# Expert weights loaded piece by piece, the root behind eight copies, and edge columns divided anew in a graph transformer layer

## The chip, the cores and the metric

The kernel runs on one core of a Trainium2 chip. The metric is the device time of one execution in microseconds (us), as the median of several runs. Before the change it is 1330.76 us (three runs, 1330.42 to 1331.67). One more execution was taken with the hardware profiler; all durations below come from it.

## The reference

There are 3125 nodes with 256 features, 53125 edges sorted by destination, and 8 experts. Everything is float32.

```python
xn = layernorm(x)
x = x + gnn(xn, W, src, dst, edge_weight) + mix(xn, Wqkv, Wout, gamma)
x = x + ffn(layernorm(x), router_w, w1, w2, w3)

def gnn(x, W, edge_row, edge_col, edge_val):     # edge_row = src, edge_col = dst
    support = x @ W
    return segment_sum(support[edge_col] * edge_val[:, None], edge_row)

def mix(x, Wqkv, Wout, gamma):                   # linear attention, 8 heads of 32
    q, k, v = heads(x @ Wqkv)
    q, k = softmax(q, axis=-1) * SCALE, softmax(k, axis=nodes)
    return layernorm_gamma(merge((k.T @ v) applied to q) @ Wout, gamma)

def ffn(x, router_w, w1, w2, w3):                # top 2 of 8 experts, hidden size 682
    gates = normalised top 2 of softmax(x @ router_w.T)
    y[e] = (silu(x @ w1[e].T) * (x @ w3[e].T)) @ w2[e].T
    return sum over e of gates[:, e] * y[e]
```

## The kernel before

The nodes are held as 125 partitions by 25 tiles. The edges come as 125 partitions by 425 columns, and the kernel sorts them by node tile itself. It cuts the 425 columns into four groups (`GC`, L36). Of each group it ranks the edges by tile, which gives every edge a chunk and a lane (a chunk is 128 edges of one tile; short tiles leave lanes empty, and `GN` is the number of chunks that always suffices). It then places each column's edges into their slots by one matmul per column in TensorE (`place`, L899): the left operand is a one-hot of the lane, the right one a one-hot of the chunk times the edge's number and times its weight. A group has `GN` chunks, before 104, 128, 136 and 144, together 512 (`CO` are the sums). `decode` (L1373) turns the placed numbers into indices for the gathers, and the source rows of a group can be gathered from then on.

**The edge loop** (L1016 on TensorE, L1448 on VectorE, L768 on ScalarE) runs over 64 turns of 8 chunks. Each chunk is gathered by GpSimd with an indirect DMA (L583) into a ring of 16 buffers; GpSimd runs ahead of the sums by at most these 16. ScalarE weighs the one-hot of the rows (L702), TensorE sums the chunk into PSUM (L946), and VectorE adds the sum to the tile's rows (L1539). Once per turn, at its second chunk, VectorE makes the next turn's one-hots (`rows_hot`, L1389). The order on each engine is written out by hand, with all other work between the chunks:

- While the chunks of one group are summed, the columns of the next group are placed. VectorE makes the one-hots of up to 4 columns per batch (`columns_hot`, L1340 and L1342), ScalarE multiplies them (`pay`, L683 and L686), TensorE places them 6 chunks later. `KTURNS` (L52) says over which turns a group's columns are spread: before, 106 columns over turns 0 to 10, 114 over 13 to 26, 123 over 29 to 42. `decode` of group g stands at the last chunk of turn `KTURNS[g][1]`, and the group's first gather is chunk `CO[g]`, at turn `TO[g]`.
- Groups 2 and 3 are ranked in the loop, two groups ahead, in five steps at the turns of `RANK_AT` (L53): mask (L1201), scan (L1206) and count, base, select (L1237), and then reduce (L1242) with the slots (L1255 to L1257).
- From turn `A_K` on TensorE projects k, from `A_V` on v and q, and multiplies k with v. In turn `A_MASK` the product is masked, and from `A_MIX` on q is transposed and mixed (L998, L1011, `use_mix` L1432). These turns count from `TO[2]` and `TO[3]`: before, `A_K` 28, `A_V` 44, `A_MASK` 51, `A_MIX` 53, `A_STD` 60.

Group 0 is ranked and placed ahead of the loop, in batches of 8 columns (`EARLY`), with a third VectorE operation (L1349) in place of half of ScalarE's; after the first three batches VectorE ranks group 1 there. That ranking waits for two matmuls that stand at place 11 of TensorE's loop over the support matrix.

**The router.** After the loop VectorE adds the mixed rows to x (L1445, `x1_added`), takes the statistics (L1547) and hands ScalarE the variance for its root (`var_ready` 3, L808); with the root VectorE normalises (L1555). Beside it TensorE transposes the tiles in 13 groups (L1076), ScalarE copies each (L802, recorded at its helper's line L643), and TensorE multiplies them with the router's weights (L1086). ScalarE's order has 4 copies (`BEFORE` is 2), then the root, then the other 9. VectorE waits for all logits at L1566. Then come the choice of experts and the placing of 56 blocks of 128 slots, sorted by expert (L1100), and at its end `pairs_placed`.

**The expert loop** runs over the 56 blocks. GpSimd gathers the block's normalised rows (`take`, L590), TensorE transposes them (L1116, `xt_psum`), multiplies them with the expert's weights (L1124), transposes the gated rows (L1132) and multiplies them down (L1139), and GpSimd adds the rows to the output (L599). TensorE waits for `expert_loaded` ahead of L1124.

**The weights** lie in `arena`, 8 experts one behind the other. What the edge loop needs lies in the same tile: experts 2 to 4 have their place free once `ctx_ready` is 1 (turn 51), experts 0 and 1 once q is projected, and experts 5 to 7 once the pairs are placed. SyncE's queue issues them in that order, six transfers each (L507, L510).

Of the kernel before, what the change touches and what calls it, by code (L numbers as in the profile page):

```python
# [6 lines left out]
def gps_layer_program(nc, x, src, dst, edge_weight, w_gnn, w_qkv, w_out, gamma, w_router, w_up, w_down,  # L7
# [16 lines left out]
    DC = D // L  # L24
    HEADS, DH = 8, 32
    HPC = L // DH
    XP = w_router.shape[1]
    H = w_up.shape[3] // 2
    HB = H // 2
    HC = -(-H // L)  # L30
# [2 lines left out]
    ROUND = 1.5 * 2.0 ** 23  # L33

    GU = 8
    GC = (82, 106, 114, 123)  # L36
    NG = len(GC)
    GN = tuple((P * n + T * (L - 1)) // L for n in GC)
    GO = tuple(sum(GC[:g]) for g in range(NG + 1))
# [3 lines left out]
    TO = tuple(c // GU for c in CO)  # L43
# [6 lines left out]
    KR = (24, 14, 14, 14)  # L50
    EARLY_RING = KH * KB // KE
    KTURNS = (None, (TO[0], TO[1] - 2), (TO[1], TO[2] - 2), (TO[2], TO[3] - 3))  # L52
    RANK_AT = (None, None, tuple(range(2, 12, 2)), tuple(range(TO[1] + 1, TO[2] - 2, 3)))  # L53
    A_K, A_V = TO[2] - 1, TO[3] - 2
    BANKS = ((0, 1, 3, 4, 5), (0, 1, 3, 4), (0, 1, 2))
    NBLK = (2 * N + XP * (L - 1)) // L
# [1 line left out]
    WCUT = 2  # L58
# [41 lines left out]
    A_MIX = A_MASK + 2  # L100
# [30 lines left out]
    with ctx:  # L131
# [23 lines left out]
        arena = sb("arena", [L, XP * EB])  # L155
# [179 lines left out]
        s_wload = [sem(f"s_wload{e}") for e in range(XP)]  # L335
# [136 lines left out]
        @block.sync  # L472
        def _(sp):
            sp.dma_start(src_i, src.rearrange("(p c) -> p c", c=C)).then_inc(s_src, 16)
            def load_x(g):
                cols = slice(g * GB * D, (g + 1) * GB * D)
                sp.dma_start(accf[0:SPLIT, cols], x_rows[0:SPLIT, cols]).then_inc(s_x[g], 16)
                sp.dma_start(accf[SPLIT:P, cols], x_rows[SPLIT:P, cols]).then_inc(s_x[g], 16)

            load_x(0)  # L480
            load_x(2)
            load_x(4)
            sp.dma_start(wgt, edge_weight.rearrange("(p c) -> p c", c=C)).then_inc(s_wgt, 16)

            wq = w_qkv.rearrange("(c p) n -> p c n", p=L)
            sp.dma_start(wqkvg[:, :, D:2 * D], wq[:, :, 2 * D:3 * D]).then_inc(s_w2, 16)
            sp.dma_start(wqkvg[:, :, 2 * D:4 * D], wq[:, :, 0:2 * D]).then_inc(s_w2, 16)
            sp.dma_start(wout_sb, w_out.rearrange("(c p) n -> p c n", p=L)).then_inc(s_w2, 16)
            sp.dma_start(wr_sb, w_router.rearrange("(c p) n -> p c n", p=L)).then_inc(s_w2, 16)
            sp.dma_start(gamma_sb, gamma).then_inc(s_w2, 16)  # L490

            for g in range(T // GB):
                sp.wait_ge(support_ready, -(-GB * (g + 1) // 2))
                cols = slice(g * GB * D, (g + 1) * GB * D)
                sp.dma_start(support_rows[0:SPLIT, cols], normf[0:SPLIT, cols]).then_inc(s_support_out, 16)
                sp.dma_start(support_rows[SPLIT:P, cols], normf[SPLIT:P, cols]).then_inc(s_support_out, 16)

            sp.wait_ge(zeros_ready, 1)
            sp.dma_start(x_out[N:N + L, :], zeros[:, 0:D]).then_inc(s_zfill, 16)


            def load_expert(e):
                n, m = 2 * H // WCUT, HC * D // WCUT
                for c in range(DC):
                    for h in range(WCUT):
                        to = e * EB + c * 2 * H + h * n
                        sp.dma_start(arena[:, to:to + n], w_up[:, e, c, h * n:(h + 1) * n]).then_inc(s_wload[e], 16)  # L507
                for h in range(WCUT):
                    to = e * EB + DC * 2 * H + h * m
                    sp.dma_start(arena[:, to:to + m],  # L510
                                 w_down[:, e, h * HC // WCUT:(h + 1) * HC // WCUT, :].rearrange("p c n -> p (c n)"))\
                        .then_inc(s_wload[e], 16)

            def loaded(e):
                sp.wait_ge(s_wload[e], 16 * (DC + 1) * WCUT)
                sp.sem_inc(expert_loaded, 1)

            sp.wait_ge(ctx_ready, 1)
            load_expert(2)
            load_expert(3)  # L520
            load_expert(4)
            sp.wait_ge(q_psum, PAIRS)
            load_expert(0)
            load_expert(1)
            loaded(0)
            loaded(1)


            sp.wait_ge(x1_added, T)
            sp.dma_start(out_rows[0:SPLIT], accf[0:SPLIT]).then_inc(x1_out, 16)  # L530
            sp.dma_start(out_rows[SPLIT:P], accf[SPLIT:P]).then_inc(x1_out, 16)
            for g in range(T // GB):
                sp.wait_ge(norm_ready, GB * (g + 1))
                cols = slice(g * GB * D, (g + 1) * GB * D)
                sp.dma_start(norm_rows[0:SPLIT, cols], normf[0:SPLIT, cols]).then_inc(norm_out, 16)
                sp.dma_start(norm_rows[SPLIT:P, cols], normf[SPLIT:P, cols]).then_inc(norm_out, 16)
            for e in range(2, 5):
                loaded(e)
            sp.wait_ge(pairs_placed, 1)
            for e in range(5, XP):  # L540
                load_expert(e)
            for e in range(5, XP):
                loaded(e)

            sp.wait_ge(y_added, 16 * NBLK)
# [93 lines left out]
        def _(act):  # L639
# [161 lines left out]
                n = tiles * DC  # L801
                copy(rxT[:, k, 0:n, :], ps[:, 4 + k, 0:n * P].rearrange("p (c n) -> p c n", n=P)).then_inc(rT_ready, 1)  # L802

            BEFORE = 2
            for g in range(2 * BEFORE):
                router_copy(g, g % 2, RP)
            act.wait_ge(var_ready, 3)
# [900 lines left out]
```

## Time and profile before

| what | value |
|---|---|
| median of the runs | 1330.76 us |
| profiled execution | 1326.25 us |
| its span, first to last instruction | 1324.5 us |
| TensorE busy | 1122.6 us (85%) |
| VectorE busy | 753.2 us (57%) |
| ScalarE busy | 579.6 us (44%) |
| GpSimd busy | 666.0 us (50%) |
| mean granted TensorE clock | 0.932 of full |
| DMA | 115.12 MB, mean 87 GB/s |

The profiled execution is one of its own, and its time is a little under the median. The span leaves out what lies around the program. Busy shares are averages over stages that have different limits, so they say little alone; a stage is read from what its engines wait for. In the rows, PE is TensorE's matmul, PEld its weight load, DVE VectorE, ACT ScalarE, POOL GpSimd and SP SyncE. A row's idle time in brackets is that of its engine just before it, with the one that ended it.

### The profile page before, as it was taken

The numbers are of one execution on the slowest core, as the hardware profiler recorded it, in microseconds if no ns is written. First come the engines' busy times: TensorE is split into PE (matmuls) and PEld (weight loads), VectorE is DVE, ScalarE is ACT, GpSimd is POOL, SyncE is SP. The second block draws the span as 40 slices with busy tenths as digits, with TensorE's granted clock in tenths as the row PEclk, the third lists the DMA queues.
The fourth block names the chain that finished last, engine by engine and source line by source line (L and its number), as shares of the span: only waits on it lengthen the run. The fifth ranks groups of instructions, "written<-read, shape, count | busy, mean of one in ns | idle before, by whom it ended". The sixth has DMA issues, their size and how long they took to land.

```text
span 1324.5 us, 18926 instructions
## 1 busy us (share of the span) xinstructions
PE 1122.6 (85%) x4902; PEld 870.9 (66%) x4903; DVE 753.2 (57%) x1416; ACT 579.6 (44%) x1684; POOL 666.0 (50%) x764
## 2 busy tenths in 40 slices
PE   0888687868878999699677766599999999999996
PEld 0785576646646887588556446467777777777774
DVE  7896888887886888946776776412222222222221
ACT  1846688568865888644323412411121112111121
POOL 0006777777777777777657710323333333333332
PEclk9997899888998999999979965799999999999999
DMA  6202334533356333363763353422212112212221
GB/s 160 78 24 84 105 107 94 106 107 106 96 95 116 108 105 107 102 109 106 261 236 100 100 118 104 152 80 33 35 32 36 32 32 32 32 32 32 35 32 20
DMA packets 46797, 115.12 MB, mean 87 GB/s; under 512 B 11588, under 2 KB 20152, under 8 KB 46603
## 3 DMA queue, kind: packets, MB, share of 16 engines
q0 software_dynamic: 35328, 81.83, 27.5%
q1 hardware_dynamic: 10690, 30.73, 6.9%
q10 hardware_dynamic: 710, 1.75, 0.6%
q8 instruction: 29, 0.48, 0.2%
q14 instruction: 40, 0.33, 0.1%
HBM read 97.20 MB, written 17.07 MB: 86 GB/s over the span
## 4 chain that ended last, share of the span: by engine, by line
PE 67%; DVE 18%; issue 7%; ACT 4%; DMA 2%; DVEq 1%; POOL 0%; POOLq 0%; ACTq 0%
PE ps L1124 20%; PE ps L946 12%; PE ps L1139 11%; PE ps L911 8%; PE ps L952 4%; DVE state L1539 4%; PE ps L1132 3%; DVE arena L1342 2%; PE ps L1011 2%; DVE arena L1206 1%; PE ps L895 1%; DVE arena L1340 1%; PE ps L1100 1%; PE ps L1086 1%; ACT state L702 1%
## 5 line engine op out<-in xcount | busy, mean ns | idle before, releaser
L583 POOL DMA_INDIRECT state<-support_table,work x512 | 489.2, 955 | 274.9 <-DVE work L1379 103.2
L946 PE MATMUL ps<-state 128*125 128x256 f32 x1024 | 312.9, 414 | 73.5 <-DVE state L1539 34.1
L946 PEld LDWEIGHTS ps<-state 128*125 128x125 f32 x1024 | 191.3, 200 | 150.8 <-issue 73.0
L1539 DVE TENSOR_TENSOR state<-state,ps 125x256 f32 x512 | 213.8, 418 | 132.7 <-PE ps L946 90.0
L1124 PE MATMUL ps<-arena,work 128*128 x896 | 268.7, 452 | 0.8 <-ACT work L643 0.7
L911 PE MATMUL ps<-arena 125*128 125x272 f32 (+3 forms) x850 | 230.7, 395 | 5.8 <-ACT arena L683 3.4
L1124 PEld LDWEIGHTS ps<-arena,work 128*128 128x128 f32 x896 | 166.4, 191 | 78.9 <-issue 3.1
L702 ACT ACTIVATE state<-state,work 128x125 f32<-128x125 f32 x512 | 162.8, 386 | 112.9 <-DVE state L1389 112.9
L1636 DVE TENSOR_TENSOR work<-ps,work 128x682 f32<-128x682 f32 x56 | 48.6, 868 | 287.1 <-ACT work L830 287.1
L683 ACT ACTIVATE arena<-arena 125x136 f32<-125x136 f32 (+3 forms) x425 | 159.4, 391 | 101.9 <-DVE arena L1342 101.6
L911 PEld LDWEIGHTS ps<-arena 125*128 125x128 f32 x850 | 164.7, 197 | 34.9 <-issue 9.6
L1139 PE MATMUL ps<-arena,work 128*128 x672 | 154.4, 379 | 0.8 <-ACT work L643 0.8
L643 ACT COPY work<-ps 128x256 f32<-128x256 f32 (+3 forms) x125 | 60.6, 485 | 183.1 <-PE ps L1132 137.2
L830 ACT ACTIVATE work<-ps 128x682 f32<-128x682 f32 x56 | 41.5, 740 | 226.7 <-PE ps L1124 226.7
L686 ACT ACTIVATE arena<-arena 125x144 f32<-125x144 f32 (+2 forms) x343 | 134.9, 393 | 0.0
L1139 PEld LDWEIGHTS ps<-arena,work 128*128 128x128 f32 x672 | 123.4, 190 | 15.7 <-issue 1.1
L599 POOL DMA_INDIRECT x_out<-work,stage_dest x56 | 89.7, 1601 | 48.1 <-POOL stage_dest L598 48.1
L598 POOL COPY stage_dest<-small 128x1 int32 (+1 forms) x56 | 10.2, 182 | 197.3 <-DVE work L1648 195.0
L1340 DVE TENSOR_TENSOR arena<-ps,arena 125x384 f32<-125x384 f32 (+3 forms) x113 | 74.4, 659 | 14.9 <-DVE state L1539 8.3
L590 POOL DMA_INDIRECT state<-norm_table,stage_token x56 | 56.6, 1011 | 46.1 <-POOL stage_token L589 44.3
L952 PE MATMUL ps<-arena 128*125 128x256 f32 x300 | 75.7, 396 | 3.0 <-ACT arena L643 3.0
L1389 DVE TENSOR_TENSOR state<-ps,work 128x1000 f32<-128x1000 f32 x64 | 76.8, 1199 | 2.3
(210 smaller groups left out, 972.8 us busy)
## 6 DMA issues: line engine op xcount, KB each, us to landing
arena<-in_w_up SPq DMA_DIRECT2D x32, 341.0 KB, 9.8
state<-support_table,work POOLq DMA_INDIRECT x512, 2.8
arena<-in_w_down SPq DMA_DIRECT2D x16, 384.0 KB, 11.6
support_table<-state SPq DMA_DIRECT2D x5, 560.0 KB
x_out<-state SPq DMA_DIRECT2D x1, 2800.0 KB
norm_table<-state SPq DMA_DIRECT2D x5, 560.0 KB
state<-in_x SPq DMA_DIRECT2D x3, 560.0 KB
state<-in_x ACTq DMA_DIRECT2D x2, 560.0 KB
```

The costliest lines, as they stand in the source:

```text
L583: pool.indirect_dma_start(out=gbuf[:, n % RG, :], out_offset=None, in_=support_table, in_offset=bass.IndirectOffsetOnAxis(ap=gidx[:, n:n + ...
L599: pool.indirect_dma_start(out=x_out, out_offset=bass.IndirectOffsetOnAxis(ap=stage_dest[k][:], axis=0), in_=Y[k], in_offset=None, compute_ ...
L683: act.activation(payload[:, 2 * k * N_g:(2 * k + 1) * N_g], hot, ACT.Copy, scale=number[:, c:c + 1]).then_inc(number_paid, 1)
L686: act.activation(payload[:, (2 * k + 1) * N_g:(2 * k + 2) * N_g], hot, ACT.Copy, scale=wgt[:, c:c + 1]).then_inc(weight_paid, 1)
L702: act.activation(hot, hot, ACT.Copy, scale=edge_w[:, n:n + 1]).then_inc(onehot_ready, 1)
L911: pe.matmul(ps[:, B_PLACE, 0:2 * N_g], eq_row(b)[:, j, :], payload[:, 2 * k * N_g:2 * (k + 1) * N_g], start=False, stop=(c + 1 == GO[g + 1 ...
L946: pe.matmul(slot_ps(n), onehot[:, n % RG, :], gbuf[:, n % RG, :], start=True, stop=True)\
L952: mm = pe.matmul(ps[0:P, bank, t % 2 * D:(t % 2 + 1) * D], xnT[:, t, c, :], wqkvg[:, c, cols], start=(c == 0), stop=(c == DC - 1))
L1124: mm = pe.matmul(ps[:, n, 0:HB], XT[:, c, :], arena[:, bass.ds(e * EB + (c * 2 * H + n * HB), HB)], start=(c == 0), stop=(c == DC - 1))
L1139: mm = pe.matmul(ps[:, 7, 0:D], GT[:, c, :], arena[:, bass.ds(e * EB + (DC * 2 * H + c * D), D)], start=(c == 0), stop=(c == HC - 1))
L1340: v.tensor_tensor(eq_row(b), numbers_ps[0:P, 0:L].unsqueeze(1).broadcast_to([P, n, L]), lane_at[:, cols].unsqueeze(2).broadcast_to([P, n, ...
L1539: v.tensor_tensor(a, a, slot_ps(n), ALU.add).then_inc(chunk_added, 1)
```

## The change

The columns of the four groups become 73, 98, 123 and 131. With that `GN` is 96, 120, 144 and 152 (again 512 chunks), `TO` is 0, 12, 27, 45, 64, and the columns of groups 1 to 3 are spread over turns 0 to 9, 12 to 24 and 27 to 41. `A_K` becomes 26, `A_V` 43, `A_MASK` 50, `A_MIX` 52 and `A_STD` 59. The ranking of group 3 stands at turns 13, 16, 19, 22 and 25 (before 14, 17, 20, 23 and 26); the one of group 2 stays at 2, 4, 6, 8 and 10.

Experts 0 and 1 are issued piece by piece, one piece every 4 chunks, from chunk 416 of the sums on (`A_MIX` x 8). Experts 2 to 7 are all issued in the expert loop, after the first block's transposes, and each piece waits until the one before it has landed. `loaded(e)` follows behind each expert's last piece.

`BEFORE` becomes 4, so that 8 of the router's copies stand ahead of the root on ScalarE, and 5 behind it.

```diff
-    GC = (82, 106, 114, 123)
+    GC = (73, 98, 123, 131)
...
-    RANK_AT = (None, None, tuple(range(2, 12, 2)), tuple(range(TO[1] + 1, TO[2] - 2, 3)))
+    RANK_AT = (None, None, tuple(range(2, 12, 2)), tuple(range(TO[1] + 1, TO[2] - 1, 3)))
...
-            def load_expert(e):
+            def weight_parts(e):
                 n, m = 2 * H // WCUT, HC * D // WCUT
                 for c in range(DC):
                     for h in range(WCUT):
                         to = e * EB + c * 2 * H + h * n
-                        sp.dma_start(arena[:, to:to + n], w_up[:, e, c, h * n:(h + 1) * n]).then_inc(s_wload[e], 16)
+                        yield arena[:, to:to + n], w_up[:, e, c, h * n:(h + 1) * n]
...
+            PARTS = (DC + 1) * WCUT
...
             sp.wait_ge(ctx_ready, 1)
-            load_expert(2)
-            load_expert(3)
-            load_expert(4)
             sp.wait_ge(q_psum, PAIRS)
-            load_expert(0)
-            load_expert(1)
+            for e in range(2):
+                for i, (to, part) in enumerate(weight_parts(e)):
+                    sp.wait_ge(chunk_summed, A_MIX * GU + (e * PARTS + i) * GU // 2)
+                    sp.dma_start(to, part).then_inc(s_wload[e], 16)
             loaded(0)
             loaded(1)
...
-            for e in range(2, 5):
-                loaded(e)
             sp.wait_ge(pairs_placed, 1)
-            for e in range(5, XP):
-                load_expert(e)
-            for e in range(5, XP):
+            sp.wait_ge(xt_psum, 1)
+            for e in range(2, XP):
+                for i, (to, part) in enumerate(weight_parts(e)):
+                    if i >= 1:
+                        sp.wait_ge(s_wload[e], 16 * i)
+                    sp.dma_start(to, part).then_inc(s_wload[e], 16)
                 loaded(e)
...
-            BEFORE = 2
+            BEFORE = 4
             for g in range(2 * BEFORE):
                 router_copy(g, g % 2, RP)
             act.wait_ge(var_ready, 3)
```

## Rows read from the trace of the kernel before

**Rows 1.** The page: its head, and a row of its DMA issues (KB each, us to landing)

```profile
span 1324.5 us, 18926 instructions
...
state<-norm_table,stage_token POOLq DMA_INDIRECT x56, 2.8
```

**Rows 2.** Chain of waits (start us, us, what): a reduce, two blocks of the expert loop

```profile
379.10 5.44 DVE arena L1242
...
1294.08 4.59 PE ps L1124 x16
...
1302.14 4.59 PE ps L1124 x16
```

**Rows 3.** Timeline (start us, us, engine, line, op, tiles, count, idle before): gathers, and L1237

```profile
104.84 1.16 POOL L583 DMA_INDIRECT state<-support_table,work  x1 [101.34 <-DVE work L1379]
...
198.85 0.95 POOL L583 DMA_INDIRECT state<-support_table,work  x1 [0.30 <-PE ps L946]
...
200.23 3.13 DVE L1237 TENSOR_TENSOR arena<-arena 125x2850 f32<-125x2850 f32 x1
...
201.35 2.82 POOL L583 DMA_INDIRECT state<-support_table,work  x1 [0.30 <-issue]
...
238.55 0.94 POOL L583 DMA_INDIRECT state<-support_table,work  x1 [1.90 <-DVE work L1379]
...
766.63 0.95 POOL L583 DMA_INDIRECT state<-support_table,work  x1 [0.30 <-PE ps L946]
```

**Rows 4.** Windows (us, busy of each engine with instructions, PEclk, DMA share, GB/s): turn 53

```profile
642.00:657.30 15.30, 9.78 (x35) 6.93 (x34) 11.17 (x25) 4.59 (x11) 7.56 (x8) 0.89 0.98 344
```

**Rows 5.** Timeline of VectorE ahead of the loop: the awaited row, two batches of group 0

```profile
62.78 0.18 DVE L1268 TENSOR_SCALAR small<-ps 128x25 f32<-128x25 f32 x1 [4.68 <-PE ps L865]
...
79.23 1.22 DVE L1340 TENSOR_TENSOR arena<-ps,arena 125x1024 f32<-125x1024 f32 x1
...
82.43 1.22 DVE L1340 TENSOR_TENSOR arena<-ps,arena 125x1024 f32<-125x1024 f32 x1
```

**Rows 6.** Timeline of VectorE in group 1's stage: rows_hot, once per turn

```profile
283.80 1.20 DVE L1389 TENSOR_TENSOR state<-ps,work 128x1000 f32<-128x1000 f32 x1
...
301.70 1.20 DVE L1389 TENSOR_TENSOR state<-ps,work 128x1000 f32<-128x1000 f32 x1
309.45 1.20 DVE L1389 TENSOR_TENSOR state<-ps,work 128x1000 f32<-128x1000 f32 x1
318.06 1.20 DVE L1389 TENSOR_TENSOR state<-ps,work 128x1000 f32<-128x1000 f32 x1
331.40 1.20 DVE L1389 TENSOR_TENSOR state<-ps,work 128x1000 f32<-128x1000 f32 x1
339.43 1.20 DVE L1389 TENSOR_TENSOR state<-ps,work 128x1000 f32<-128x1000 f32 x1
```

**Rows 7.** Timelines of ScalarE, TensorE and VectorE in the router stage

```profile
781.32 0.58 ACT L643 COPY work<-ps 128x500 f32<-128x500 f32 x1 [2.03 <-PE ps L1076]
783.74 0.58 ACT L643 COPY work<-ps 128x500 f32<-128x500 f32 x1 [1.84 <-PE ps L1076]
795.55 0.22 ACT L808 ACTIVATE small<-small 125x25 f32<-125x25 f32 x1 [11.23 <-DVE small L1306]
...
796.34 1.84 PE L1086 MATMUL ps<-small,work 128*125 128x8 f32 x8 [7.81 <-ACT work L643]
...
799.15 0.58 ACT L643 COPY work<-ps 128x500 f32<-128x500 f32 x1 [2.39 <-PE ps L1076]
...
805.04 1.87 DVE L1555 TENSOR_SCALAR state<-state,small  x5 [0.23 <-issue]
815.54 0.37 DVE L1566 TENSOR_TENSOR work<-ps,small 125x200 f32<-125x200 f32 x1 [8.62 <-PE ps L1086]
```

**Rows 8.** Chain of waits: the first rows of the expert loop

```profile
848.94 6.45 DMA state<-norm_table,stage_token
```

**Rows 9.** The transfers of the up weights, by tile: 32 issues, time to landing

```profile
DMA to landing us min/median/max: 2.9/9.8/13.2
```

More of the change, by code:

```diff
@@ L506, in load_expert @@
                         to = e * EB + c * 2 * H + h * n
-                        sp.dma_start(arena[:, to:to + n], w_up[:, e, c, h * n:(h + 1) * n]).then_inc(s_wload[e], 16)
+                        yield arena[:, to:to + n], w_up[:, e, c, h * n:(h + 1) * n]
                 for h in range(WCUT):
                     to = e * EB + DC * 2 * H + h * m
-                    sp.dma_start(arena[:, to:to + m],
-                                 w_down[:, e, h * HC // WCUT:(h + 1) * HC // WCUT, :].rearrange("p c n -> p (c n)"))\
-                        .then_inc(s_wload[e], 16)
+                    yield (arena[:, to:to + m],
+                           w_down[:, e, h * HC // WCUT:(h + 1) * HC // WCUT, :].rearrange("p c n -> p (c n)"))
+            PARTS = (DC + 1) * WCUT
             def loaded(e):
-                sp.wait_ge(s_wload[e], 16 * (DC + 1) * WCUT)
+                sp.wait_ge(s_wload[e], 16 * PARTS)
                 sp.sem_inc(expert_loaded, 1)
             sp.wait_ge(ctx_ready, 1)
-            load_expert(2)
-            load_expert(3)
-            load_expert(4)
             sp.wait_ge(q_psum, PAIRS)
-            load_expert(0)
-            load_expert(1)
+            for e in range(2):
+                for i, (to, part) in enumerate(weight_parts(e)):
+                    sp.wait_ge(chunk_summed, A_MIX * GU + (e * PARTS + i) * GU // 2)
+                    sp.dma_start(to, part).then_inc(s_wload[e], 16)
             loaded(0)
```

## The prediction, made before the changed kernel had run

> **What bounds the kernel now.** I read the page first: a span of 1324.5 us in a profiled execution of 1326.25 us, 4.5 us under the median of 1330.76 [rows 1]. Then the chain of waits, which cuts the span into four stages. From 857 us to the end it is TensorE alone: one block of 128 token slots every 8.06 us, 1294.08 to 1302.14 [rows 2]. Nothing in the change touches those matmuls.
>
> The edge loop before it (104.84 to 776 us) looks mixed in the page, so I went to GpSimd's timeline. Each of the 512 gathers takes 0.95 us, and 0.30 us lie between two: 1.25 us each, 10.0 us per turn of eight, 640 us in all [rows 3]. First and last gather start 661.8 us apart, which is 511 x 1.25 = 638.8 plus 23.0 us of stalls. So the gathers are the bound, and other engines cost time only where they stall them. By differences between starts the stalls are: 0.2 at the start, 1.9 at gather 78, 1.6 at gather 104 (the first of group 1, waiting for L1379), 2.9 at gather 195, and 16.4 in turns 44 to 60. In turns 53 and 54 VectorE was busy 11.2 us of a turn of 15.3 us [rows 4].
>
> Ahead of the loop VectorE has the columns of group 0: eight every 3.20 us [rows 5]. Behind the loop, the router: TensorE waits 7.81 us for ScalarE, and VectorE 8.62 us for TensorE [rows 7]. Last, the first rows of the expert loop need 6.45 us to land [rows 8], against a median of 2.8 us [rows 1].
>
> **Start of the gathers: -6.0 us.** Group 0 has 73 columns instead of 82, N_g 96 instead of 104. Behind the waiting row at 62.78 VectorE did 82 - 24 = 58 columns, now 49. At 0.40 us per column (3.20/8) nine save 3.6; the two chunk operations of each column write 96 instead of 104 values, which takes about 0.14 us from each batch of 3.20, 0.9 for those six. Ranking group 1 handles 98 columns instead of 106: of about 9 us behind 62.78 that scale with it, 0.7. Ranking group 0 saves 0.7 ahead of the row at 62.78, and that wait of 4.68 us for TensorE moves with it, since TensorE's order there starts from the statistics behind that ranking. What VectorE saves between them (1.5 us) is swallowed by the same wait. Sum 5.9, and one place fewer at the tail (0.1). Bounds: 5.2 if x's arrival, and not the ranking, starts the statistics, 6.5 if the tail shortens more.
>
> **Group 1: 0.** At the hand-over, gather CO[1] waits for VectorE's decode. Reduce and decode now fall in one turn (chunks 83 and 87; before 83 and 95), but turn 10 loses its columns, and the gather waited for is 96 and not 104. VectorE's own clock, from the first gather: 112.4 us at chunk 81 before (217.2 - 104.8), 111.8 now (one batch of 0.95 less, 0.4 more for ranking 123 columns); 2.0 to the reduce at 113.8; reduce 5.4 (123 columns took 5.44 [rows 2]), slots 0.8, four additions 2.0, map 0.5, first three steps of decode and semaphore 1.1: 123.6. The gathers alone would be there at 120.2. So 3.4 us of stall, 3.7 before. Bounds -1.5 and +2.
>
> **Group 2: +5.6 us, the largest unknown.** Before, 114 columns lie over 14 turns, two batches a turn; now 123 over 13, three batches. A VectorE turn with two batches is 8.03 us (331.40 to 339.43), with three 8.60 (309.45 to 318.06) [rows 6]; with the wider N_g of 144 and ten columns in about half of the turns I take 8.72. Ranking group 3 adds to single turns: scan 17.91 - 8.03 = 9.9, base 13.35 - 8.03 = 5.3 [rows 6], mask and select about the length of L1237 each (3.1 us for 114 columns [rows 3]), 3.5; all 6.5% more for 131 columns, where they are not waiting: 23.2 in sum. From gather 96 (time zero), rows_hot of chunk 97 stands at 9.5; thirteen turns of 8.72 and 23.2 bring chunk 201 to 146.1; 2.2 to the reduce, 5.8 for it, 4.4 for what follows: 158.5. The gathers alone need 150. So a stall of 8.5 at gather 216 in all, where group 2 had 2.9 before, at gather 195: +5.6. The lag never reaches the 16 buffers (20 us), so nothing is added by the ring. Lower bound 0: if the 8.7 us in which VectorE stands idle inside the scan and base turns are taken up by the fuller turns. Upper bound +10: 9.05 us per turn, 4.4 more over thirteen.
>
> A rule stands against the larger late groups. The row shows gather 77 taking 2.82 us instead of 0.95 while L1237, a tensor_tensor with both inputs in SBUF, ran 3.13 us [rows 3]. The Trainium skill (SBUF, State Buffer, section "Who interferes with whom") says that VectorE's second input goes through the read port that it shares with GpSimd, but that a tensor_tensor left descriptor making alone in its probe. By that remark the two stalls have another cause and stay as they are; by the row they grow with L1237, at most 0.25 us each. The trace goes against the remark. In my sum both lie inside VectorE's time at each hand-over, so either way it stays.
>
> **Group 3 and the mixing: 0.** It begins with VectorE about 3 us later against the gathers, has 131 columns over 15 turns (8.73 each, before 8.79) and one more turn to catch up. From turn 44 on everything moves one turn forward as a whole, with its 16.4 us of stalls. Bounds -3 (the four k shifts no longer share the turn of decode) and +2. The last gather's landing (about 7 us) ends the loop in both.
>
> **Weights off the loop: 0.** In turns 53 and 54, 344 GB/s flow [rows 4], and gathers land in up to 9.5 us instead of 2.8, but the sums run 20 us and more behind them, so nothing waits for a landing. Experts 0 and 1 are now asked for every four chunks from chunk 416 to 460, under the same cover; without it each late landing would cost up to 6.7. SP has nothing queued behind these waits before x1_added at 775.8.
>
> **Router: -8.2 us.** Today copies 1 to 4 go every 2.42 us (781.32, 783.74), then ScalarE holds the fifth until the root, at 795.55; copy 7 comes at 799.15 [rows 7]. With eight ahead of the root, copy 7 is at 783.74 + 3 x 2.41 = 790.97, 8.2 earlier. Copy 8 ends at 793.96, 1.6 before the root's input: the root doesn't move; what waits behind it is copy 9 (due 795.8). VectorE's normalising ends at 806.91 [rows 7] and the logits would be there at 815.54 - 8.2 = 807.3, so TensorE is still last by 0.4. Bounds 6 (a copy late by one period, root with it) and 8.6.
>
> **First block: -3.6 us.** Experts 5 to 7 (18 transfers) are asked for just ahead of the first rows, which land in 6.45 us [rows 8]; now nothing is in flight until TensorE has transposed block 0. At 2.8 us [rows 1]: 3.6 less. Then SP sends 36 pieces, one at a time. The first need for expert 2 comes some 14 blocks (113 us) later. Bounds 2.5 and 6 (TensorE's first block keeps the upper clock that it loses at 851 us, 7.1 us instead of 4.6).
>
> **Sum** -6.0 + 0 + 5.6 + 0 - 8.2 - 3.6 = -12.2: 1314.0 against the profiled 1326.25, and 1318.6 against the median.
>
> **Rivals.** (1) VectorE keeps up in group 2, no added stall: 1313.0. For: those 8.7 us of idle time. Against: they follow TensorE's own wait for the scan. Chance 0.2. (2) The weights cost the loop: turns 53 and 54 are each 5.3 us over their 10. If that is theirs, 10.7 less: 1308. Against: VectorE is busy or waiting for its own chain there. 0.07. (3) The change doesn't do what it says in the router: x1_added, not the copies, holds the transposes, so copies 5 to 8 stay late. 1318.6 + 8.2 = 1326.8. Against: the last addition ends at 785.8. 0.04. (4) Slower: pieces one at a time arrive after TensorE wants them. Expert 7 is wanted after 49 blocks of 8.06, 395 us; 36 pieces must each land in under 11.0 us. Rows give 2.9 to 13.2 us, median 9.8 [rows 9], measured in bursts. At 13.2 they need 475, 80 late: 1399. From 11.3 on, more than the gain is gone. Against: alone, the first of a burst took 2.9. 0.05.
>
> To (4) the Trainium skill (DMA: Bandwidth & Descriptors, section "Anatomy of one DMA") adds that each transfer pays a fixed 2.0 us and then moves at 436 GB/s, so pieces in series lose speed. An estimate by it is 2.8 us per piece, some 100 us for 36, and the forecast would stand; the 2.9 of the row agrees.
>
> **Numbers.** Forecast 0.64, rivals 0.20, 0.07, 0.04, 0.05. Range 1310 to 1325: it holds the first rival and half of the forecast's bounds on either side, and leaves out (2), (3) and (4). A measurement of this kernel tells about 0.2% (2.7 us) from no change; faster 0.92, same 0.03 (the forecast's own tail and part of (3)), slower 0.05 from (4).
>
> **What would show it.** First gather at 98.8. Gather 96 waits for decode, about 3.4 in all; gather 216 waits 5 to 6, and gathers near 190 add 3 (no wait there: rival 1). Turns 52 to 59 still stall 16 us (about 6: rival 2). TensorE's 7.81 before L1086 and VectorE's 8.62 before L1566 nearly gone. First rows land in about 2.8. Block period 8.06 throughout; any wait of L1124 for a landing means rival 4. I am wrong if VectorE's turns in group 2 are well off 8.7.

## The result and the profile after

The changed kernel takes 1319.32 us (median of 6, 1318.23 to 1321.17) against 1330.29 us before: a ratio of 0.9924, interval 0.9913 to 0.9935, 11.0 us less. The forecast was 1318.6, the range 1310 to 1325. The total was met; four of its terms were not, and part of the agreement is luck, as the next table shows. Its last column is read from one profiled execution of each kernel.

| step | forecast | in the two profiles |
|---|---|---|
| first gather | -6.0 | -5.9 (104.84 to 98.96) |
| stalls up to the first gather of group 1, with it | 0 | +2.7 (3.7 to 6.4) |
| stalls up to the first gather of group 2, with it | +5.6 | +1.3 (2.9 to 4.2) |
| stalls behind it, nearly all in the mixing | 0 | +4.5 (16.4 to 20.9) |
| last gather to the additions (L1445) | 0 | +2.0 (9.2 to 11.2) |
| additions to the first rows' gather | -8.2 | -7.9 (73.1 to 65.2) |
| landing of the first rows | -3.6 | -3.7 (6.45 to 2.78) |
| first L1124 to the end | 0 | +0.4 (467.6 to 468.0) |
| sum | -12.2 | -6.6 (span 1324.5 to 1317.9) |

The spans differ by 6.6 us, the medians by 11.0. The profiled execution of before (1326.25 us) was 4.0 us under the median of its kernel, that of the changed kernel (1319.66) on it. Executions of before spread from 1325.8 to 1332.7 us, so one profile of each kernel can't size a term of 3 us in the edge loop. A stall is the time by which the start of a gather comes later than 1.25 us behind the one before it. It leaves out the 0.30 us that lie between any two gathers, which the idle time in a row's brackets holds.

The gathers on GpSimd's timeline of the changed kernel, with the first one, the two that wait for a decode, the two that L1238 (before L1237) stretches, and the last [rows 3]:

```profile
98.96 1.16 POOL L584 DMA_INDIRECT state<-support_table,work  x1 [95.46 <-DVE work L1380]
...
197.93 3.30 POOL L584 DMA_INDIRECT state<-support_table,work  x1 [0.30 <-issue]
...
225.28 0.99 POOL L584 DMA_INDIRECT state<-support_table,work  x1 [4.06 <-DVE work L1380]
...
342.80 3.33 POOL L584 DMA_INDIRECT state<-support_table,work  x1 [0.30 <-issue]
...
379.49 0.94 POOL L584 DMA_INDIRECT state<-support_table,work  x1 [2.10 <-DVE work L1380]
...
769.22 0.95 POOL L584 DMA_INDIRECT state<-support_table,work  x1 [0.30 <-issue]
```

First to last is 670.26 us, which is 511 x 1.25 = 638.75 and 31.5 of stalls (before 23.0). What was gained ahead of the loop is spent in it: the last gather starts at 769.22, 2.6 us later than before.

The router stage: ScalarE's eighth copy and the root, VectorE's last group of normalising, and the row that waited 8.62 us for TensorE [rows 7]:

```profile
797.97 0.57 ACT L644 COPY work<-ps 128x500 f32<-128x500 f32 x1 [1.84 <-PE ps L1077]
800.13 0.22 ACT L809 ACTIVATE small<-small 125x25 f32<-125x25 f32 x1 [1.59 <-DVE small L1307]
...
809.63 1.87 DVE L1556 TENSOR_SCALAR state<-state,small  x5 [0.24 <-issue]
811.94 0.37 DVE L1567 TENSOR_TENSOR work<-ps,small 125x200 f32<-125x200 f32 x1 [0.44 <-PE ps L1087]
```

ScalarE is idle 1.59 us between the copy and the root: the root didn't move, 19.74 us behind the start of the additions (before 19.73). VectorE's wait is 0.44 us, and no more than that is left to gain here from TensorE.

The first rows of the expert loop in the chain of waits [rows 8], the landings of the up weights by tile [rows 9], and all TensorE waits from 849 us to the end (first four lines):

```profile
845.56 2.78 DMA state<-norm_table,stage_token
```

```profile
DMA to landing us min/median/max: 2.8/3.1/4.0
```

```profile
PE ps L1133 <- DVE work L1637: 1.6, 1, 1.6
PE ps L1140 <- ACT work L644: 0.8, 1, 0.8
PE ps L1125 <- ACT work L644: 0.7, 1, 0.7
PE ps L1125 <- issue: 0.3, 1, 0.3
```

A piece alone lands in 3.1 us in the median, where 9.8 stood in bursts, and no matmul waits for one. Experts 2 to 7 are in by 966 us.

### The profile page after: what moved, and what is told of

It is laid out like the page before. It is cut to its first block, busy times and chain, and to the rows that moved or that the text cites. A ratio compares the mean times of both kernels' runs of the same rounds, so it can differ in the third digit from the quotient of the medians.

```text
span 1317.9 us, 18948 instructions
## 1 busy us (share of the span) xinstructions
PE 1127.5 (86%) x4902; PEld 872.2 (66%) x4903; DVE 752.6 (57%) x1429; ACT 584.2 (44%) x1693; POOL 665.9 (51%) x764
## 4 chain that ended last, share of the span: by engine, by line
PE 69%; DVE 17%; issue 7%; ACT 4%; DMA 2%; DVEq 1%; POOL 0%; POOLq 0%; ACTq 0%
PE ps L1125 20%; PE ps L947 12%; PE ps L1140 11%; PE ps L912 8%; DVE state L1540 5%; PE ps L953 5%; PE ps L1133 3%; DVE arena L1343 2%; PE ps L1012 2%; PE ps L1087 1%; PE ps L896 1%; DVE arena L1207 1%; PE ps L1101 1%; ACT arena L695 1%; DVE arena L1341 1%
## 5 line engine op out<-in xcount | busy, mean ns | idle before, releaser
L912 PE MATMUL ps<-arena 125*128 125x304 f32 (+3 forms) x850 | 238.6, 401 | 12.4 <-ACT arena L687 7.9
L684 ACT ACTIVATE arena<-arena 125x152 f32<-125x152 f32 (+3 forms) x425 | 160.8, 393 | 85.8 <-DVE arena L1343 84.8
L687 ACT ACTIVATE arena<-arena 125x152 f32<-125x152 f32 (+2 forms) x352 | 139.5, 396 | 0.0
L599 POOL COPY stage_dest<-small 128x1 int32 (+1 forms) x56 | 10.2, 182 | 197.3 <-DVE work L1649 195.3
L1341 DVE TENSOR_TENSOR arena<-ps,arena 125x384 f32<-125x384 f32 (+2 forms) x120 | 75.5, 629 | 14.2 <-DVE state L1540 7.6
```

The costliest lines, as they stand in the source:

```text
L684: act.activation(payload[:, 2 * k * N_g:(2 * k + 1) * N_g], hot, ACT.Copy, scale=number[:, c:c + 1]).then_inc(number_paid, 1)
L687: act.activation(payload[:, (2 * k + 1) * N_g:(2 * k + 2) * N_g], hot, ACT.Copy, scale=wgt[:, c:c + 1]).then_inc(weight_paid, 1)
L912: pe.matmul(ps[:, B_PLACE, 0:2 * N_g], eq_row(b)[:, j, :], payload[:, 2 * k * N_g:2 * (k + 1) * N_g], start=False, stop=(c + 1 == GO[g + 1 ...
L1341: v.tensor_tensor(eq_row(b), numbers_ps[0:P, 0:L].unsqueeze(1).broadcast_to([P, n, L]), lane_at[:, cols].unsqueeze(2).broadcast_to([P, n, ...
```

## The experiments

Times are medians. The first time behind "against", and each ratio, is to the kernel before, measured on the same chip beside the experiment. The changed kernel itself was not measured again beside the experiments, so a difference to its 1319.32 us is one between separate measurements, in which the kernel before took 1329.68 to 1331.35 us; where such a difference is small, the ratios to the kernel before are the safer measure. From an execution's profile I give the start of the first gather, the sum of stalls, the part of it behind chunk A_V x 8, which is chunk 344 in the changed kernel and 352 in the kernel before ("late stalls"), VectorE's lag (from the start of a chunk's gather to the end of its addition), and the time from the last gather to the additions ("tail").

**The three parts alone.** First the root:

```diff
-            BEFORE = 2
+            BEFORE = 4
```

> The kernel before with the root behind eight copies alone (BEFORE = 4). My theory: TensorE's 7.81 us ahead of L1086 goes, the logits are there 8.2 us earlier and nothing else moves: 8.2 us less than before, and from the start of L1445 to the first rows' gather 64.9 us instead of 73.1. Rival (the additions hold the transposes, the copies come late anyway): 0. Second rival (the eighth copy pushes the root): a gain of 6 or less, with the root's row later than 19.7 us after the start of L1445.

Measured: 1322.36 against 1329.69 (ratio 0.9941, 0.9924 to 0.9957), 7.3 us less. From the additions to the first rows' gather 64.4 us, the root at 19.74. The theory holds, and both rivals are out. With the loads still as before, the first rows landed in 7.24 us in this profile (before 6.45), so 0.8 us came back there.

The weights: the changed kernel with `GC`, `RANK_AT` and `BEFORE` of before.

> The kernel before with the weights' order alone. My theory: only the landing of the first rows changes, 6.45 to about 2.8 us: 3.7 us less; the stalls of the gathers in turns 44 to 60 stay at 16 us. Rival (the 10.7 MB of weights cost turns 53 and 54 their 5.3 us each): up to 10.7 us less besides, and those turns last 10 us. Rival on the other side (weights in the expert loop disturb it): the time from the first L1124 to the end is more than 1 us over the 467.6 us of before.

Measured: 1327.91 (0.9985, 0.9973 to 0.9998), 1.8 us less; the expected 3.7 lies just outside the interval (0.3 to 3.6). The rows land in 2.80 us, and the expert loop lasts 467.7. The profile shows late stalls of 22.5 us, not 16.4 and not fewer. The two turns with the masking, by VectorE's rows_hot, in the kernel before (10.7 MB of weights in flight) and in this one, where the first piece is issued at 674.2 us and these turns hold no weights:

```profile
640.63 1.20 DVE L1389 TENSOR_TENSOR state<-ps,work 128x1000 f32<-128x1000 f32 x1
657.71 1.20 DVE L1389 TENSOR_TENSOR state<-ps,work 128x1000 f32<-128x1000 f32 x1
672.71 1.20 DVE L1389 TENSOR_TENSOR state<-ps,work 128x1000 f32<-128x1000 f32 x1
```

```profile
643.05 1.20 DVE L1390 TENSOR_TENSOR state<-ps,work 128x1000 f32<-128x1000 f32 x1
660.62 1.20 DVE L1390 TENSOR_TENSOR state<-ps,work 128x1000 f32<-128x1000 f32 x1
675.63 1.20 DVE L1390 TENSOR_TENSOR state<-ps,work 128x1000 f32<-128x1000 f32 x1
```

17.08 and 15.00 us with the burst, 17.57 and 15.01 without: the traffic costs these turns nothing, and rival 2 of the prediction falls. Of the extra 6.1 us of stalls in this profile, 3.7 stand by gather 432, at 660.2 us and ahead of the first piece: VectorE's lag was already 15.9 us at chunk 360 (before 12.6). The other 2.4 come in a turn from 730 to 742 us that lasted 12.2 us at a mean granted clock of 0.86, where the three turns ahead of it lasted 10.5 at 1.00. Such a turn also stands in kernels without pieces (the root alone, the columns alone), and is taken up again under group 3 below.

The columns: the kernel before with `GC` and `RANK_AT` of the change.

> The kernel before with the columns divided 73, 98, 123, 131 alone (and RANK_AT with it). In the changed kernel's trace the first gather starts 5.9 us earlier, but the last one 2.6 us later, with 31.5 us of stalls against 23.0. Theory: these 8.5 us belong to the columns (VectorE and the width N_g), so here too the last gather starts 1 to 4 us later than before, and the whole is 2 to 6 us slower than before. Rival (the spread weights or the clock's chance cause them): stalls of 23 to 26 us and a whole that is 3 to 6 us faster than before.

Measured: 1330.02 (0.9996, 0.9983 to 1.0009), 0.3 us more, so 2 to 6 slower was too much, and the rival's 3 to 6 faster is out as well. First gather at 98.52, last at 767.92, stalls 30.7, of these 20.2 late. So the changed kernel's 31.5 us go with its columns: the kernels with the new columns, where nothing in the ranking or decode was edited besides, show 27.9, 30.7 and 31.5 us, those with the old ones 23.0, 24.4, 26.1, 26.6 and 29.1. The 23.0 of before is the lowest of them; against their mean of 25.8 the changed kernel has 5.7 us more and not 8.5. The columns win 6 us ahead of the loop and lose them in it.

Only the hold of experts 5 to 7, everything else as before:

```diff
+            sp.wait_ge(xt_psum, 1)
             for e in range(5, XP):
                 load_expert(e)
```

> The kernel before, with the loads of experts 5 to 7 held until the first block is transposed; experts 0 to 4 as before. Theory: this alone gives all that the weights' order gives, 3.7 us less by the first rows' landing. Rival (moving experts 2 to 4 out of the edge loop matters too): it gives 1 us or more less than the kernel with the weights' order alone.

Measured: 1326.44 (0.9971, 0.9959 to 0.9982), 3.3 us less, rows in 2.79 us, late stalls 16.4. One wait in SyncE's queue gives all that the weights' order gives, and the rival is out: moving experts 2 to 4 shows no gain.

**The parts against the whole.** The changed kernel with the loads of the last experiment:

> The changed kernel with the weights as before, but experts 5 to 7 held until the first block is transposed: the loads of experts 0 to 4 are back in the edge loop. Theory (the weights cost the edge loop nothing, whatever traffic they make): the same as the changed kernel within 2 us, about 1319, and turns of VectorE in the masking stage within 0.6 us of the same. Rival (spreading the loads is worth something in the loop): slower than 1322.

Measured: 1318.33 (four runs, 1315.20 to 1319.96), late stalls 17.5. No loss from having 10.7 MB in bursts in the edge loop again; the rival falls.

The changed kernel with the old columns:

```diff
-    GC = (73, 98, 123, 131)
+    GC = (82, 106, 114, 123)
```

> The changed kernel with the old columns 82, 106, 114, 123. Theory (the columns alone measured 0 +-1.7 us): within 2 us of the changed kernel, 1319 to 1321; first gather near 105, stalls of 23 to 29 us. Rival (the new columns are worth the 3 us that the three parts measured alone leave of the 11): 1322 or more.

Measured: 1317.60 (1316.23 to 1319.12), first gather at 106.25, stalls 26.1. The changed kernel's 1319.32 is, if anything, above it, but the intervals of the two ratios overlap: its new columns show no gain. The three parts alone add up to 7.3 + 1.8 - 0.3 = 8.8 us against 11.0 together; the intervals of the single ratios (1.7 to 2.2 us each way) cover that. The profiles name a part of the gap too: with the loads as before the first rows landed in 6.45 us in the kernel before, but in 7.24 with the root moved and in 7.79 with the new columns, and the hold takes that away.

**Where the lag comes from.** The changed kernel with another division:

```diff
-    GC = (73, 98, 123, 131)
+    GC = (73, 106, 123, 123)
-tuple(range(TO[1] + 1, TO[2] - 1, 3)))
+tuple(range(TO[1] + 1, TO[2] - 2, 3)))
```

> The changed kernel with the columns divided 73, 106, 123, 123: the start is as early, group 3 has 123 columns over 15 turns (8.2 instead of 8.73), and group 2 123 over 14 turns (8.8 instead of 9.46). Theory (the stalls behind turn 44 are the lag that VectorE brings out of group 3, beyond the ring): lag at A_V back to 12 or less, 16 to 18 us of stalls there instead of 20.9, total stalls 24 to 27, last gather near 764, and 1314 to 1316. Rival (the lag comes from the wider N_g or from the clock's chance): stalls stay at 20 to 22 and the time at 1318 to 1320.

Measured: 1314.68 (1311.87 to 1317.14), 4.6 us under the changed kernel; ratio to before 0.9886, 0.9859 to 0.9912, which just clears the changed kernel's 0.9913 to 0.9935. At chunk A_V x 8 VectorE's lag is 7.6 us (changed kernel 13.5, before 9.9), and the late stalls are 14.0 instead of 20.9. That part of the theory holds, though the size is one profile's: the two kernels with these columns at the end of this section show 18.8 and 17.3. Total stalls are 26.9, at the upper end, for a cost that I had not seen sits at gather 96:

```profile
230.36 0.94 POOL L584 DMA_INDIRECT state<-support_table,work  x1 [8.21 <-DVE work L1380]
```

With 106 columns over ten turns the decode of group 1 is late by 7.9 us.

Next, the reduce of group 2's ranking moved behind that decode, in the changed kernel:

```diff
-    RANK_AT = (None, None, tuple(range(2, 12, 2)), ...
+    RANK_AT = (None, None, (2, 4, 6, 8, 11), ...
```

> The changed kernel with the reduce of group 2's ranking one turn later, chunk 91 instead of 83, so that it stands behind the decode of group 1 (chunk 87) on VectorE. Theory (gather 96 waits for VectorE, which has reduce and decode in one turn): reduce and slots are 6.2 us, so the wait at gather 96 falls from 3.8 us to 0 to 0.5. But VectorE has no less to do and comes as much later against the gathers: of the 3.5 us most comes back as lag, as a larger stall at gather 216 or behind turn 43, and the whole moves by less than 2 us. Rival (the wait is lost time of its own): 3 to 4 us less in all, 1315 to 1316.

Measured: 1317.98 (1316.96 to 1320.84), 1.3 us less. The wait at gather 96 is gone (3.75 to 0), and at gather 216 stands:

```profile
379.77 0.95 POOL L584 DMA_INDIRECT state<-support_table,work  x1 [4.51 <-DVE work L1380]
```

Gather 216 starts at 379.77, in the changed kernel at 379.49: the 3.8 us came back whole. Total stalls are 31.2 against 31.5. Here a wait of the gathers for VectorE was no loss of its own, since VectorE had a full load; what is left to pay is less work for it, or a longer stage.

**The stretched gathers.** L1237 of the changed kernel in four parts:

```diff
-                steps.link(v.tensor_tensor(by_tile(running, g), by_tile(running, g), by_tile(in_tile, g), ALU.mult))
+                for t0, t1 in even(T, 4) if g >= 2 else [(0, T)]:
+                    r = by_tile(running, g)[:, t0:t1, :]
+                    steps.mark(v.tensor_tensor(r, r, by_tile(in_tile, g)[:, t0:t1, :], ALU.mult))
+                steps.wait()
```

> The changed kernel with L1237 (the product of two SBUF tensors, 3.4 and 3.6 us) cut into four operations of 0.9 us, for groups 2 and 3. Theory (while such an operation runs, GpSimd can't write a gather's descriptors, and gets through between two of them): no gather is stretched by more than 0.9 us, the stalls of 2.35 and 2.38 us at gathers 80 and 191 become 1 us or less, and the hand-overs, which are VectorE's, keep their absolute times, so that the waits at gathers 96 and 216 grow instead: the whole the same within 1.5 us. Rival (the stretched gathers have another cause): still one gather of 2.5 us or more in each of the two places.

Measured: 1323.17 (1322.16 to 1324.07), 3.9 us over the changed kernel and 5.2 over the kernel with the later reduce, which was measured beside it: slower, not the same. In the first place the gathers did what the theory says:

```profile
197.99 3.57 DVE L1240 TENSOR_TENSOR arena<-arena 125x738 f32<-125x738 f32 x4
198.37 1.37 POOL L584 DMA_INDIRECT state<-support_table,work  x1 [0.30 <-issue]
200.04 1.37 POOL L584 DMA_INDIRECT state<-support_table,work  x1 [0.30 <-PE ps L947]
201.72 0.95 POOL L584 DMA_INDIRECT state<-support_table,work  x1 [0.30 <-PE ps L947]
```

Two are stretched by 0.4 us where one was stretched by 2.35. In the second place two are stretched by 0.8 and 0.5 us, 1.3 in sum where the theory had at most 1; there one was stretched by 2.38. So the cause is the operation itself. That a long VectorE operation alone doesn't do it stands in the trace of before, where gathers run through L1242, which has one SBUF input, and through L1201, which is a tensor_tensor like L1237 and as long, but has its second input in PSUM:

```profile
133.63 3.12 DVE L1201 TENSOR_TENSOR arena<-arena,ps 125x2850 f16<-125x2850 f32 x1
133.83 0.95 POOL L583 DMA_INDIRECT state<-support_table,work  x1 [0.30 <-issue]
135.08 0.95 POOL L583 DMA_INDIRECT state<-support_table,work  x1 [0.30 <-issue]
...
220.15 5.49 DVE L1242 TENSOR_REDUCE arena<-arena 125x114 f32<-125x2850 f32 x1
220.73 0.94 POOL L583 DMA_INDIRECT state<-support_table,work  x1 [0.30 <-issue]
221.97 0.94 POOL L583 DMA_INDIRECT state<-support_table,work  x1 [0.30 <-issue]
```

Yet the waits at gathers 96 and 216 grew from 3.75 and 1.80 to 5.9 and 4.1 us, and total stalls from 31.5 to 34.4. That GpSimd no longer waits there was worth nothing, since it then waits for VectorE; why VectorE came later by more than the 0.2 us that the four parts take longer than one is open.

**The slow landings.** The decode of the changed kernel with one more operation:

```diff
-                v.tensor_copy(gidx[:, at], target).then_inc(gidx_ready, 1)
+                steps.link(v.tensor_scalar(spread_w, ps[:, B_PLACE, N_g:2 * N_g], 0.0, lane24, ALU.is_equal, ALU.mult))
+                v.tensor_tensor(gidx[:, at], target, spread_w, ALU.add).then_inc(gidx_ready, 1)
```

> The changed kernel with one more VectorE operation per decode: slots whose edge weight is 0, empty ones, gather row lane x 24 instead of all row 0 (weight 0, so the sums are the same). Theory (the last dozen chunks of each group are empty, all their 128 rows are row 0 of the table, and the landing grows from 2.8 to 8.9 us because one row is read again and again): landings stay at 2.7 to 3.5 us through the ends of the groups, the time from the last gather to the additions falls from 11.2 to about 6, some 4 to 5 us less in all: 1314 to 1316. Rival (the slow landings are due to something else that recurs): landings at the ends of groups still 7 to 9 us, and 0.5 to 1.5 us slower for the added operations.

Measured: 1316.29 (1311.39 to 1316.85), 3.0 us less than the changed kernel, where 4 to 5 were expected; the ratio to before, 0.9887 (0.9860 to 0.9915), overlaps the changed kernel's by a hair. The tail is 4.7 instead of 11.2. Landings of the gathers between 757 and 775 us, in the changed kernel and in this one:

```profile
DMA to landing us min/median/max: 4.9/7.1/8.9
```

```profile
DMA to landing us min/median/max: 2.7/2.8/2.8
```

The ends of the other groups lie at 2.6 to 2.9 us too, where the changed kernel's rise to between 8.2 and 9.1; single landings elsewhere reach 4.8. The slow landings were the empty chunks, whose 128 rows all were row 0 of the table. The gain is 3.0 and not 6.5 us: in the profile the first gather starts 1.2 us later (in the kernels with the new columns it lies between 98.5 and 100.4), and the stalls are 2.5 us more, 1.7 of them at gather 216, which waits 3.5 us (changed kernel 1.8). The added operation stands on VectorE's path at each decode; that it costs these 1.7 us was not tested by itself.

**The version that beats both.** Columns 73, 106, 123, 123 with the spread rows:

> Columns 73, 106, 123, 123 and empty slots gathering spread rows, both on the changed kernel. They took 4.6 and 3.0 us alone, in different places (stalls behind A_V, and the landing of the last gathers). Theory: they add, 1311 to 1313, with 14 us of stalls behind A_V and 4.7 us from the last gather to the additions. Rival (VectorE's longer decodes eat it, as the 3.5 us at gather 216 showed): 1314 or more.

Measured: 1314.03 (0.9873, 0.9857 to 0.9890), no better than the columns alone, as the rival said, if only by 0.03 us. The tail is 4.1 us, but late stalls are 18.8, and the lag at A_V x 8 is 11.2 us instead of 7.6. The rival's reason is not borne out at the hand-overs: gather 96 waits 5.9 us (7.9 with the columns alone), and the first gather of group 2 doesn't wait. What makes the lag larger is open.

The same with the reduce of group 2 at chunk 91 as well:

> The kernel with columns 73, 106, 123, 123 and spread rows, and with the reduce of group 2 at chunk 91. There the wait at gather 96 was 7.9 us. Theory (as for the reduce alone, but group 3 now has room to catch up): the wait falls to 1 to 3 us, half of the gain comes back as stalls later, 2 to 4 us less than without the later reduce. Rival (all comes back): the same within 1 us.

Measured: 1310.66 (1309.26 to 1310.99; ratio to before 0.9840, 0.9824 to 0.9857): by the medians 19.6 us under the kernel before (1330.29) and 8.7 under the changed one, the fastest of all, and 3.4 less than without the later reduce, which was measured beside it and whose runs all lie higher. By the times the theory holds. By the stalls it does not: the wait at gather 96 fell from 5.9 to 0.8 us, the one at the first gather of group 2 rose from 0 to 3.5, late stalls are 17.3, and the total is 30.0 against 30.2, so in the profiles it all came back. These two executions are only 1.8 us apart, and 1.2 of that is an earlier first gather. Where the 3.4 us of the medians come from is open.

## Why the prediction was right, and where it was not

**What bounds the kernel** was read rightly: gathers at 1.25 us, with all other engines costing time only by stalls.

**Start of the gathers (-6.0): right.** -5.9 in the profile, and at 98.52 in the columns alone.

**Router (-8.2): right.** -7.9 in the profile, -7.3 by the medians. Copy 8 and the root fell as worked out.

**First block (-3.6): right in the mechanism.** 6.45 to 2.78 us; by medians 3.3 alone and 1.8 with the moved weights, whose interval (0.3 to 3.6) reaches it. The clock bonus behind its bound of 6 did not come: the first block's matmuls took 7.3 us, before 7.1, with the granted clock at its lower level (1.2 GHz) from 848.0 to 854.8 us, before from 851.1 to 861.4. It fell in a stretch in which TensorE had little to do (845 to 848 us: busy 0.32 us).

**Weights off the loop (0): right as far as shown.** The masking turns are the same with and without them, and putting them back costs nothing. What the pieces themselves do is less settled, as the paragraph on group 3 says.

**Group 1 (0): wrong, +2.7 us.** The mis-sized term is VectorE's time at the reduce. I charged 0.4 us for ranking 123 columns instead of 114 and put the reduce at 113.8 us behind the first gather; it stands at 116.7 (215.70 - 98.96). The mask and scan turns took 0.4 and 0.6 us longer, the select turn 0.4, and two turns in which VectorE waits for TensorE 0.9 and 1.4 more; TensorE's mean granted clock was 0.50 and 0.86 in these two, before 0.56 and 1.00. The sum had no term for that.

**Group 2 (+5.6): wrong in size, +1.3.** I priced a turn with three batches at 8.72 us. VectorE's rows_hot in that stage of the changed kernel, to be read with [rows 6]:

```profile
263.37 1.20 DVE L1390 TENSOR_TENSOR state<-ps,work 128x1000 f32<-128x1000 f32 x1
271.77 1.20 DVE L1390 TENSOR_TENSOR state<-ps,work 128x1000 f32<-128x1000 f32 x1
289.71 1.20 DVE L1390 TENSOR_TENSOR state<-ps,work 128x1000 f32<-128x1000 f32 x1
298.41 1.20 DVE L1390 TENSOR_TENSOR state<-ps,work 128x1000 f32<-128x1000 f32 x1
307.09 1.20 DVE L1390 TENSOR_TENSOR state<-ps,work 128x1000 f32<-128x1000 f32 x1
```

8.40, 8.70 and 8.68 us with three batches; the 8.60 us that I had taken for the lighter kind was one of the heavier. The scan turn is 17.94, where mine was 8.72 + 9.9 and 6.5% more of the 9.9, 19.3 us. From gather 96, chunk 201 is at 141.9 us and not 146.1. Both errors stem from one row each for a kind of turn. Rival 1, which let this group add nothing, was nearer to the measured term than the forecast of 5.6: +1.3 here, and +0.7 in the columns alone and in the kernel with the loads put back.

**Group 3 and the mixing (0): wrong, +4.5,** outside its bounds. I let the lag of 3 us fade over one more turn. It did not: VectorE was 13.5 us behind at chunk A_V x 8 instead of 9.9, and the ring of 16 buffers then turned lag into stalls. The division with 123 columns in group 3 shows it from the other side: 7.6 us behind, 14.0 us of late stalls. Not all of the 4.5 is lag. By gather 472, at 717 us, the changed kernel has 17.9 us of late stalls, and the kernel before 15.8 by gather 480, which has the same place in its order: 2.1 more. The other 2.4 come in the two turns behind it. A turn there in the kernel before, and the one in the changed kernel (columns as in [rows 4]):

```profile
716.60:727.10 10.50, 8.16 (x41) 6.58 (x40) 7.16 (x16) 3.47 (x10) 7.54 (x8) 1.00 0.36 100
```

```profile
717.20:729.40 12.20, 9.83 (x39) 7.55 (x38) 7.17 (x15) 3.47 (x10) 7.67 (x9) 0.86 0.44 128
```

TensorE's granted clock fell to its lower level (0.50 of full, 1.2 GHz) at 721.7 us for 3.4 us, and the turn lasted 1.7 us longer; the next one took 9.9 us at 0.83, before 8.9 at 0.81, which the clock does not explain. TensorE had stood idle from 718.0 to 720.3 us, as it does in the same place of the turns in which the clock stays at 1.00. Among the turns behind the masking, every profile has one that lasts 12.2 us (in one kernel 11.2) at a reduced clock, and all kernels but three have a second: the kernel before, the one with the hold alone and the changed one with the loads put back, which with the new columns then has late stalls of 17.5. All nine kernels with the weights in pieces have the second, and two of the five without. So the pieces may have a part in it; no experiment separates that from chance. The late stalls over all profiles: 16.4, 16.4, 17.4, 17.6 and 22.5 with the old columns, 17.5, 20.2 and 20.9 with the new ones, and 19.8 to 21.1 with the new ones and one more edit.

**The tail was not in the sum as a change: +2.0.** "About 7 us in both" was 7.2 before and 8.9 after. I had seen the slow landings and not asked what makes them.

So the sum for the columns, -6.0 + 5.6 = -0.4, agrees with the measured +0.3 only by luck. In the two profiles the same terms and the three that were left at zero come to +4.6, as one term too large stands against three missing ones; and the profile of before lies 4.0 us under its median. The rest, -8.2 and -3.6, carried the forecast, and the experiments bear both out. Of the rivals, 2, 3 and 4 are out; rival 1 is out by its total of 1313.0, but was the better account of group 2.

## What to carry to other kernels

Where one engine issues at a fixed pace and the others follow through a ring, keep the account of the follower's lag from stage to stage: a wait that was taken away at one hand-over came back at the next here, as the follower had no less work. Before a transfer is moved, look at what it lands beside; here a single wait in the queue gave as much as the whole reordering. And padding that points every lane to the same row is not free: in this kernel it made the slowest gathers. Last, before a stall is put down to an edit, compare the granted clock of the same turn in both kernels.

## What the runs showed of the hardware

- An indirect gather of 128 rows, all the same row of the table, lands later and later in a series: 2.8 us grows to 8.9 us over a dozen at 1.25 us each (up to 10.2 in the kernel before); with 128 different rows the same gathers land in 2.6 to 2.9 us.
- While a tensor_tensor of 3.1 to 3.6 us with both inputs in SBUF runs on VectorE, the issue of one gather on GpSimd stretches from 0.95 to between 2.82 and 3.80 us and ends about 0.8 us behind the operation; with the operation in quarters, two stretch to 1.37 in one place, and to 1.71 and 1.47 in the other. A tensor_tensor of 3.12 us with one input in PSUM and a tensor_reduce of 5.49 us with one input don't stretch any. The Trainium skill (SBUF, State Buffer, section "Who interferes with whom") says that a VectorE instruction with two SBUF inputs contends with a GpSimd instruction that reads SBUF, and the traces agree if a gather counts as one. The same section says that a tensor_tensor did not stall DMA in a probe; for the issue of these gathers the traces show otherwise, 2.82 us against 0.95.
- One transfer of 341 KB at a time lands in 2.8 to 4.0 us, beside gathers and scatters. The Trainium skill (DMA: Bandwidth & Descriptors, section "Anatomy of one DMA") fits a transfer issued by GpSimd as 2.0 us plus its bytes at 436 GB/s, and the prediction's estimate by it, for SyncE's transfers, was 2.8. The trace has 3.1 in the median and agrees at the lower end.
- Bursts of such transfers in the same place of the program: the first rows behind them landed in 6.45, 7.24 and 7.79 us in three kernels, and in 2.8 with none in flight.
